# Eight pipeline steps instead of four in a turn of the hardware loop, with the buffer rings kept at four slots

### Which function is being tuned?

```python
# x: (128, 128, 256), adj: (128, 128, 128)
h = relu(layernorm(x))          # layer 0: attention, three hops
alpha = adj * exp(leaky_relu(si[:, :, None] + sj[:, None, :] + ab))
T = alpha / (sum(alpha, -1) + 1e-12)
x = x + relu(h @ Wk[0] + bk[0] + T @ h @ Wk[1] + bk[1] + T @ T @ h @ Wk[2] + bk[2])

h = relu(layernorm(x))          # layer 1: two hypergraph convolutions
r = layernorm(relu(hyper(h, adj, W1, b1))) * gamma + beta
x = x + hyper(r, adj, W2, b2) + h

h = relu(layernorm(x))          # layer 2: scores against neighbours
q, k = split(h @ W_qk.T)
w = sum((q @ k.T) / 8 * adj, -1)
x = x + softmax(w, over the nodes) * (h @ W_v.T)

h = relu(layernorm(x))          # layer 3: mean over neighbours
x = x + relu(concat(h, adj @ h / max(deg, 1e-6)) @ W.T)
```

### What was edited?

The constant that sets the number of steps in a turn goes from 4 to 8. A new constant, SLOTS, stays at 4 and takes its place wherever it stood for the number of slots in a ring: in the shapes of four tiles, the semaphores of the loads, the lag of the loads, and the slot index of each part. The loop makes 6 turns of eight steps (pairs 8 to 55) in place of 14 turns of four (pairs 4 to 59), and the steps written out are i = -3 to 7 and i = 56 to 66. The core of the diff:

```diff
-UNROLL = 4
+UNROLL = 8
+SLOTS = 4
...
-        pair_in = sb("pair_in", [N, UNROLL, G * (D + 2 * N)])
-        aT_late = sb("aT_late", [N, UNROLL, G, N])
+        pair_in = sb("pair_in", [N, SLOTS, G * (D + 2 * N)])
+        aT_late = sb("aT_late", [N, SLOTS, G, N])
...
-                    return 16 * ((self.i - lag) // UNROLL + 1)
-                return self.turns[(self.u - lag) // UNROLL]
+                    return 16 * ((self.i - lag) // SLOTS + 1)
+                return self.turns[(self.u - lag) // SLOTS]
...
             with engine.Fori(1, PAIRS // UNROLL - 1) as turn:
                 counts = {c: engine.snap(turn * UNROLL + c) for c in range(-3, UNROLL + 4)}
-                turns = {t: engine.snap((turn + t + 1) * 16) for t in (-1, 0, 1)}
+                turns = {t: engine.snap((turn * (UNROLL // SLOTS) + t + 1) * 16)
+                         for t in range(-1, UNROLL // SLOTS + 1)}
                 for u in range(UNROLL):
                     step(Step(turn * UNROLL + u, u, counts, turns))
...
-                if s.on(-UNROLL) and s.past(0):
+                if s.on(-SLOTS) and s.past(0):
                     sp.wait_ge(x1_done, s.n(0))
-                    load_pair(s.slot(-UNROLL, UNROLL), s.i + UNROLL)
+                    load_pair(s.slot(-SLOTS, SLOTS), s.i + SLOTS)
...
-                    norm(0, x_in[:, s.slot(k, UNROLL)], rstd[0], s.n(k))
+                    norm(0, x_in[:, s.slot(k, SLOTS)], rstd[0], s.n(k))
```

More of the change, by code:

```diff
@@ L101, in build_program @@
         node_w2 = sb("node_w2", [N, G, 1])
-        node_inv = sb("node_inv", [N, UNROLL, G, 1])
-        gm = sb("gm", [N, UNROLL, G, N])
+        node_inv = sb("node_inv", [N, SLOTS, G, 1])
+        gm = sb("gm", [N, SLOTS, G, N])
         tT_hi, tT_lo = split("tT", [N, G, N])
@@ L208, in build_program @@
         WK, BK, W1, W2, WQKV, W3 = range(1, 7)
-        pair_loaded = [sem(f"pair_loaded{k}") for k in range(UNROLL)]
-        late_loaded = [sem(f"late_loaded{k}") for k in range(UNROLL)]
+        pair_loaded = [sem(f"pair_loaded{k}") for k in range(SLOTS)]
+        late_loaded = [sem(f"late_loaded{k}") for k in range(SLOTS)]
         stored = sem("stored")
@@ L334, in step @@
             def step(s):
-                if s.on(-UNROLL) and s.past(0):
+                if s.on(-SLOTS) and s.past(0):
                     sp.wait_ge(x1_done, s.n(0))
-                    load_pair(s.slot(-UNROLL, UNROLL), s.i + UNROLL)
+                    load_pair(s.slot(-SLOTS, SLOTS), s.i + SLOTS)
                 if s.on(0):
[L339 to L342, removed]
+                    if s.past(SLOTS):
+                        sp.wait_ge(ak_ready, s.n(SLOTS))
+                        sp.wait_ge(aT_done, s.n(SLOTS))
+                    load_late(s.slot(0, SLOTS), s.i)
                 if s.on(3):
@@ L477, in propagate @@
                         last = pe.matmul(ph_ps[:, n * N:(n + 1) * N], h1[:, g, c * N:(c + 1) * N],
-                                         gm[:, s.slot(k, UNROLL), g], start=True, stop=True)
+                                         gm[:, s.slot(k, SLOTS), g], start=True, stop=True)
                     if g == G - 1:
@@ L511, in propagate2 @@
                     pe.wait_ge(yp_done, s.n(k))
-                    last = pe.matmul(conv_ps[:, g], gm[:, s.slot(k, UNROLL), g], yp[:, g], start=True, stop=True)
+                    last = pe.matmul(conv_ps[:, g], gm[:, s.slot(k, SLOTS), g], yp[:, g], start=True, stop=True)
                     if g == G - 1:
@@ L533, in mean_k @@
                     pe.wait_ge(qk_copied, s.n(k))
-                    a4 = s.slot(k, UNROLL)
+                    a4 = s.slot(k, SLOTS)
                     pe.wait_ge(late_loaded[a4], s.loads(k))
@@ L674, in aT_part @@
                 if s.on(k):
-                    act.wait_ge(late_loaded[s.slot(k, UNROLL)], s.loads(k))
+                    act.wait_ge(late_loaded[s.slot(k, SLOTS)], s.loads(k))
                     if s.past(k + 2):
                         act.wait_ge(out_ready, s.n(k + 2))
-                    copy(aT_hi[:, s.slot(k, 2)], aT_late[:, s.slot(k, UNROLL)]).then_inc(aT_hi_done, 1)
+                    copy(aT_hi[:, s.slot(k, 2)], aT_late[:, s.slot(k, SLOTS)]).then_inc(aT_hi_done, 1)
             def gm_part(s, k):
@@ L683, in gm_part @@
                     act.wait_ge(node_inv_done, s.n(k))
-                    copy(gm[:, s.slot(k, UNROLL)], gram_ps[:, :, 0:N]).then_inc(gm_done, 1)
+                    copy(gm[:, s.slot(k, SLOTS)], gram_ps[:, :, 0:N]).then_inc(gm_done, 1)
             def tT_part(s, k):
@@ L894, in stats0 @@
                 if s.on(k):
-                    x4_slot = s.slot(k, UNROLL)
+                    x4_slot = s.slot(k, SLOTS)
                     dve.wait_ge(pair_loaded[x4_slot], s.loads(k))
@@ L935, in node_sizes @@
                     dve.wait_ge(node_w2_done, s.n(k))
-                    dve.scalar_tensor_tensor(out=node_inv[:, s.slot(k, UNROLL)], in0=gram_ps[:, :, N:],
+                    dve.scalar_tensor_tensor(out=node_inv[:, s.slot(k, SLOTS)], in0=gram_ps[:, :, N:],
                                              scalar=0.0, in1=node_w2[:], op0=ALU.is_gt, op1=ALU.mult)\
@@ L942, in aT_rest @@
                     dve.wait_ge(aT_hi_done, s.n(k))
-                    rest(aT_lo[:, s.slot(k, 2)], aT_late[:, s.slot(k, UNROLL)], aT_hi[:, s.slot(k, 2)])\
+                    rest(aT_lo[:, s.slot(k, 2)], aT_late[:, s.slot(k, SLOTS)], aT_hi[:, s.slot(k, 2)])\
                         .then_inc(aT_done, 1)
@@ L977, in alphas @@
                         last = dve.scalar_tensor_tensor(out=alpha[:, g], in0=z_exp[:, g], scalar=1.0,
-                                                        in1=a_in[:, s.slot(k, UNROLL), g],
+                                                        in1=a_in[:, s.slot(k, SLOTS), g],
                                                         op0=ALU.mult, op1=ALU.mult,
@@ L1001, in sum1 @@
                     dve.scalar_tensor_tensor(out=x1[:], in0=y0_ps, scalar=0.0,
-                                             in1=x_in[:, s.slot(k, UNROLL)],
+                                             in1=x_in[:, s.slot(k, SLOTS)],
                                              op0=ALU.max, op1=ALU.add).then_inc(x1_done, 1)
@@ L1021, in r_scaled @@
                     dve.scalar_tensor_tensor(out=r_pre[:, g], in0=r_ps[g],
-                                             scalar=node_inv[:, s.slot(k, UNROLL), g], in1=b1_rows[:],
+                                             scalar=node_inv[:, s.slot(k, SLOTS), g], in1=b1_rows[:],
                                              op0=ALU.mult, op1=ALU.add).then_inc(r_pre_done[g], 1)
@@ L1046, in sum2 @@
                         last = dve.scalar_tensor_tensor(out=x2[:, s.slot(k, 2), g], in0=conv_ps[:, g],
-                                                        scalar=node_inv[:, s.slot(k, UNROLL), g],
+                                                        scalar=node_inv[:, s.slot(k, SLOTS), g],
                                                         in1=xh[:, s.slot(k, 2), g],
```

### What did one profiled run look like?

How to read it: one execution, slowest core, us unless ns; L and a number is a source line. 1 busy time by engine, 2 the same in 40 slices (tenths; PEclk the granted TensorE clock), 3 DMA queues, 4 the chain that set the end, 5 groups by cost and what they waited for, 6 DMA issues and landing times.

```text
span 1662.1 us, 34352 instructions
## 1 busy us (share of the span) xinstructions
PE 1536.6 (92%) x11164; PEld 1447.8 (87%) x11164; DVE 1302.2 (78%) x4495; ACT 1070.0 (64%) x2695; POOL 646.3 (39%) x1164
## 2 busy tenths in 40 slices
PE   4799999999999999999999999999999999999984
PEld 3689989989899898989989898998989989899973
DVE  3588878878787887878878787887878788788863
ACT  2466666666676666667657666666667667666752
POOL 1234433433443443434434434444334334343431
PEclk9799999999999999999999999999999999999997
DMA  3100111011011011011011011011101101101000
GB/s 136 33 33 30 45 40 43 30 45 38 29 44 39 29 44 38 29 45 38 29 45 38 29 44 39 29 44 38 43 31 44 39 29 44 35 32 36 11 17 20
DMA packets 29187, 63.23 MB, mean 38 GB/s; under 512 B 3360, under 2 KB 11808, under 8 KB 29088
## 3 DMA queue, kind: packets, MB, share of 16 engines
q1 hardware_dynamic: 29088, 62.28, 10.7%
HBM read 45.49 MB, written 16.78 MB: 37 GB/s over the span
## 4 chain that ended last, share of the span: by engine, by line
PE 68%; DVE 13%; issue 12%; ACT 4%; POOL 3%; DMA 0%; DVEq 0%; POOLq 0%; SPq 0%; ACTq 0%
PE psum L360 18%; PE psum L362 17%; PE psum L361 17%; PE psum L394 7%; PE psum L512 3%; DVE yp L1036 3%; DVE row_sum L986 2%; PE psum L415 2%; DVE w_nmax L1076 1%; PE psum L536 1%; POOL rstd L1181 1%; PE psum L447 1%; ACT normed L644 1%; DVE stats L874 1%; DVE r_pre L1021 1%
## 5 line engine op out<-in xcount | busy, mean ns | idle before, releaser
L360 PE MATMUL psum<-wk_hi,h0T_hi 128*128 128x256 f32 (+1 forms) x768 | 224.6, 292 | 21.8 <-DVE h0T_lo L827 21.7
L1212 POOL TENSOR_TENSOR binc<-inc_t,edge_inv 128x256 f32<-128x256 f32 x64 | 39.5, 617 | 494.3 <-DVE edge_inv L926 494.3
L1176 POOL TENSOR_TENSOR var_eps<-moments,eps_ln 128x2 f32<-128x2 f32 x256 | 61.9, 242 | 415.4 <-DVE moments L879 415.4
L362 PE MATMUL psum<-wk_hi,h0T_lo 128*128 128x256 f32 (+1 forms) x768 | 219.0, 285 | 0.0
L361 PE MATMUL psum<-wk_lo,h0T_hi 128*128 128x256 f32 (+1 forms) x768 | 218.4, 284 | 0.0
L1181 POOL TENSOR_TENSOR rstd<-var_eps,minus_half 128x2 f32<-128x2 f32 x256 | 180.0, 703 | 21.2 <-POOL var_eps L1176 2.2
L644 ACT ACTIVATE normed<-x,shift,rstd_deg 128x256 f32<-128x256 f32 x128 | 70.1, 594 | 171.2 <-DVE shift L888 171.2
L360 PEld LDWEIGHTS psum<-wk_hi,h0T_hi 128*128 128x128 f32 x768 | 147.3, 192 | 30.1 <-DVE h0T_lo L827 26.9
L874 DVE BATCH_NORM_STATS2 stats<-x 128x6 f32<-128x256 f32 x384 | 142.7, 414 | 28.4 <-issue 28.3
L360 PE MATMUL psum<-w_hi,rT_hi 128*128 128x256 f32 x512 | 161.3, 315 | 0.0
L644 ACT ACTIVATE normed<-x,shift,rstd 128x256 f32<-128x256 f32 x256 | 140.4, 602 | 28.9 <-DVE shift L888 28.9
(11 more groups left out here) (154 smaller groups left out, 5288.9 us busy)
## 6 DMA issues: line engine op xcount, KB each, us to landing
pair_in<-in_pairs SPq DMA_DIRECT2D x64, 512.0 KB, 3.3
out_x<-x SPq DMA_DIRECT2D x64, 256.0 KB, 2.0
aT_late<-in_pairs SPq DMA_DIRECT2D x64, 128.0 KB, 3.1
x<-in_w SPq DMA_DIRECT2D x2, 512.0 KB, 8.6
wk_f<-in_wk SPq DMA_DIRECT2D x1, 770.0 KB, 6.0
w_f<-in_w SPq DMA_DIRECT2D x1, 512.0 KB, 7.7
v_sb<-in_wqkv SPq DMA_DIRECT2D x1, 384.0 KB, 9.0
wv<-in_wv SPq DMA_DIRECT2D x1, 256.0 KB, 3.4
```

Of the source, the lines that this page charges most:

```text
L360: pe.matmul(dst, lh, rh, start=first, stop=False)
L362: last = pe.matmul(dst, ll, rh, start=False, stop=n == len(terms) - 1)
L1176: pool.tensor_tensor(var_eps[layer][:], moments[layer][:, :, 1], eps_ln[:], ALU.add)\
```

### How fast was the old version?

| quantity | before |
|---|---|
| time, median of 3 (us) | 1667.21 (1667.02 to 1667.37) |
| time of the profiled execution (us) | 1663.87 |
| span of the profiled execution (us) | 1662.1 |
| TensorE matmul busy | 1536.6 us, 92% |
| VectorE busy | 1302.2 us, 78% |
| ScalarE busy | 1070.0 us, 64% |
| GpSimd busy | 646.3 us, 39% |
| mean granted TensorE clock | 0.979 |
| chain that ended last | TensorE 68%, VectorE 13%, issue 12% |
| traffic of the loads and stores | 62.28 MB, 10.7% of the 16 DMA engines |

### What did the forecast say?

The prediction took TensorE to bound the kernel. Eight edges gone at 5.13 us give 41.0 us; with possible costs of head arithmetic and straight code it took 39 us off, forecasting 1628 us, range 1621 to 1641.

### Faster or slower?

The edit saved 2.4% of the run time.

| quantity | before | after |
|---|---|---|
| time, median of 4 (us) | 1667.16 (1667.02 to 1667.37) | 1627.36 (1624.29 to 1629.33) |
| ratio after / before | | 0.9759, 95% interval 0.9741 to 0.9778 |
| time of the profiled execution (us) | 1663.87 | 1629.33 |
| span of the profiled execution (us) | 1662.1 | 1627.5 |
| TensorE matmul busy | 1536.6 us, 92% | 1523.4 us, 94% |

The change takes off 39.8 us, 2.4%. The windows of the kernel after, cut at the first incidence product (the matmul that reads `binc` and `inc_t`) of successive steps, show what became of the step with a jump. The columns are those of the earlier trace rows; the first three rows are a plain step, a step with a jump and the step behind it, the fourth is another step with a jump.

The account below looks back on a forecast made before the run.

Parts of the forecast that it names:

- The direction and the mechanism: Whole loop: eight edges on the chain that sets the end go, work and transfers unchanged; chance of faster 0.93.
- an edge costs 5.13 us: Step holding the end of a loop turn: 28.70 us against a 23.57 us mean of the other three; eight save 41.0 us.
- The jumps that stay: Head of each turn: 19 counts computed instead of 14 could add 0.8 us per remaining edge, 4 us in all.
- both pauses of VectorE: VectorE at each edge: 2.26 and 2.18 us, put down to jump back, registers at the head and first instructions after.
- A longer body that can't be supplied as the short one is: Loop body: each of 48 steps meets a pause like 2.26 us, adding 108 us, ending near 1734; slower had chance 0.03.
- Straight code: Eight more steps written out ahead of and behind the loop: costs at most about a microsecond, 7.43 matmuls a us against 7.47.

### Why was the prediction right, and where its steps missed?

**The main cause.** The kernel got faster because each jump back of the hardware loop holds up the pipeline, and 13 jumps became 5. Written out with no jump at all the kernel took 1614.16 us against 1667.19: the jumps are worth 53 us. With 5 jumps instead of 13 but the old body of four steps it took 1634.14 us, so the number of jumps alone gives 33 of the 39.8 us. The rest is mostly a lower price of those that stay, 4.20 us before and 3.03 after: 5 x 1.17 = 5.9 us.

**The direction and the mechanism** were as forecast: the steps with a jump lie on the chain that sets the end, the work of a plain step does not change (23.67 us before and after), and the time fell to 1627.36 us where 1628 was forecast, with a range of 1621 to 1641. That the number came so close is luck, as terms of the sum were off and made up for each other.

**The price of a jump was too high.** The step "an edge costs 5.13 us" (an edge is the end of a turn, with its jump back) set the step with the jump against the mean of the three that follow it. The first of those, 23.30 us, starts late and makes up part of the loss, so it lowers the mean and belongs to the cost; the edge chosen was also the dearest of the 13, 4.68 us by pairs. Read from pairs of steps, over all 13, it is 4.20 us. Eight jumps are then 33.6 us, not 41.0, and the kernel with five jumps and the old body shows just that, 33 us.

**The jumps that stay were to become up to 0.8 us dearer**, by the longer arithmetic at the head of a turn. They became 1.17 us cheaper. This step failed because the prediction put both pauses of VectorE down to the jump, the registers and the first instructions after it. The chain of work in the old kernel (start, duration in us; DVEq is VectorE's sequencer, L299 the line of the loop) shows how little the registers take:

```profile
829.53 0.07 DVEq L299
829.60 0.65 DVE x L1001
830.26 2.04 issue
832.30 0.06 DVEq L299
832.36 0.05 issue
832.41 0.69 DVE h0T_lo L827
833.10 2.06 issue
835.16 0.04 DVEq L1008
```

The branch back ends at 829.60, and the one register instruction that VectorE runs at the head, 0.06 us long, comes 2.70 us later; at all 13 jumps it is 2.70 to 3.01 us, and at the five of the new kernel 2.79 to 3.17. The other counts are computed through the turn, each ahead of its use (the one at L1008 ahead of the statistics), and not at the head as the description of the kernel has it. So the arithmetic is not what the first pause consists of, and the longer arithmetic could not make a jump 0.8 us dearer. The second pause, 28.3 us over the 13 jumps, depends on where VectorE's loop begins in its code. With 60 idle instructions put ahead of it in the old kernel, and no other change but the tile they write, that pause vanished at all 13 jumps and the kernel took 1636.94 us instead of 1667.19; TensorE's wait for the tile behind that pause fell from 30.9 to 3.7 us. With the eight-step loop entered at pair 4, where its head lies in the old place, the pause came back and a jump cost 4.41 us. Writing out four more steps ahead of the loop had moved the head by chance to a better place. That VectorE waits there for a block of its code is an inference. The packets of an instruction queue agree with it: in the old kernel one starts within each of the 26 pauses, and with the 60 instructions ahead the two of a jump start 0.5 to 0.6 us apart, at one pause. Which engine's code they hold was not shown.

The Trainium skill, in "Runtime: NRT & Kernel Launch", section "Instruction fetch mechanics", says that an engine fetches its code ahead in blocks, in order, and that a taken branch to a block outside its window has to wait for a DMA to bring it. The pauses of 2.2 to 2.8 us at the jumps of VectorE agree. The section gives blocks of 16 KiB, which the packets of one instruction queue show (1.62 MB / 99 = 16 KB), while those of the other are half as large (0.67 MB / 82 = 8 KB); for that queue the measurement decides.

**A longer body that can't be supplied as the short one is** was named as the way to a slower kernel. Half of it came true: TensorE now stands 2.16 us at each jump with nothing but its own issue ahead, and the instruction queue that moved 17 packets in the whole kernel of four steps moved 99. But that is paid at the jump, not in every step. In the kernel without jumps TensorE was busy for 97 to 98% of three stretches of 100 us while its code came in once. At the jumps it took back a part of the gain: where the clock held, a jump of the new kernel costs 2.33 to 2.48 us, close to TensorE's own pause of 2.16, while the kernel with the 60 added instructions and a body of four, where TensorE has no such pause, pays 1.80. No run isolated that difference. A body of four steps, about 4 x (11164 + 11164) / 64 = 1396 instructions of TensorE, was held from turn to turn, to go by these packets; one of eight, 2791, was not. That the queue is TensorE's is inferred: written out without a loop, the kernel moved 90 packets on it, one for each 248 of its 22,328 matmuls and weight loads, and 80 packets of half the size on the other queue, one for each 138 of the other 11,007 instructions; and in the new kernel a packet of this queue starts 0.3 to 0.7 us ahead of each pause of TensorE. The same section of the Trainium skill gives TensorE a store of 2,048 instructions, and these two counts lie on either side of it.

**Straight code** was to cost at most about a microsecond, worked out from 7.43 matmuls a us in two written-out steps against 7.47 in three plain ones. The plain steps hold 530 matmuls in 70.70 us, not 529, which is 7.50 a us, and the same working would then give 1.7 us for eight steps of 23.67. No such loss showed: the plain step keeps 23.66 to 23.67 us when everything is written out.

So the forecast of 39 us off came out near the 39.8 measured because misses met: 7.4 us too much for the eight jumps that went, 5.9 us that were not seen at the five that stayed, and 2 us that were set aside for arithmetic and straight code and did not show (41.0 - 7.4 + 5.9 = 39.5).

**What stays open.** The pace of the drain behind the last step: at a granted clock of 0.82 in place of 0.89 the same 378 matmuls of TensorE took 5.2 us longer there. The kernel with its loop entered at pair 4 drained at 0.89 like the one before; the one with the 60 added instructions, the one without jumps and the one with five jumps and the old body drained at 0.81 or 0.82. Which executions get which was not settled. Whether it accounts for the 5 us over which the four times after spread is open too: their mean granted clocks are 0.986, 0.983, 0.984 and 0.984 from the fastest to the slowest, which does not put them in order.

### What carries over to other kernels?

Cost a jump of a hardware loop from pairs of steps around it, over all turns, and look at each engine's own issue pauses there: fewer jumps are worth their number times that cost, and what writing the loop out entirely gains is the upper bound (53 us of 1667 here). Before lengthening a body, look at where its head lies: some idle instructions ahead of the loop on the one engine that pauses twice gave 30 us with the old body. On TensorE here a body of four steps jumped without a pause of that engine's own, and lengthening it to eight gave that up. No run put the two gains together: a body of four steps with VectorE's code moved and five jumps at 1.80 us would end, by an estimate from these runs, near 1667.2 - 54.7 + 5 x 1.80 = 1621.5 us.

### What did the runs show of the hardware?

- A pause that belongs to the place of the code: 60 instructions of about 0.06 us each, put ahead of the loop on VectorE, took a 2.18 us pause away at each of 13 jumps, while the pause ahead of it grew from 2.26 to 2.77 us.
- The granted clock falls behind some of the stands of TensorE that such pauses cause: in the steps with a jump of the kernel before it was 1.00 where the step took 26.87 to 26.98 us and 0.94 or 0.95 where it took 28.03 to 28.69. In the kernel after, two of five jumps fell to 0.94 and cost 3.9 to 4.0 us against 2.3 to 2.5 for the others; behind TensorE's pause its matmuls then start 0.215 us apart instead of 0.117, the lower of its two levels (1.2 and 2.4 GHz). The length of the stand did not decide alone: in the kernel before, the clock fell behind stands of TensorE of 1.87 to 2.44 us and held behind three of 1.85, 1.95 and 1.97; in the kernel after it fell behind 1.98 and 2.24 and held behind 2.05, 2.23 and 2.27. With stands of 1.16 to 1.40 us, in the kernel whose VectorE code was moved, no jump lost the clock.
